# One cast and the projected PSUM bank in place of a cast and a scaled copy, for the query and key parts

## The chip, the core and the metric

The kernel runs on one core of a Trainium2 chip. A core has a matrix engine (TensorE, PE in the rows), a vector engine (VectorE, DVE), an engine for activation functions (ScalarE, ACT), a general-purpose engine (GpSimd, POOL) and an engine that only issues DMAs here (SyncE, SP). They run at the same time, each through its own list of instructions, and wait for one another by semaphores. SBUF is the working memory, PSUM the memory that TensorE writes: eight banks of 128 partitions x 512 floats. The metric is the time of one execution on the device in microseconds (us), as the median of several runs.

## What is computed

The input is `x`, 8 batches of 512 tokens of 128 numbers. Two layers follow each other, each with a normalisation before and after and an addition of its input. Below is the first layer, cut to what the change touches; the second (eight experts of width 336 behind a router) is untouched.

```python
xn = rmsnorm(x, norm1_w)
q = (xn @ wq).reshape(B, S, 16, 8)          # and k, v likewise: 16 heads of 8
qI = (xn @ idx_wq).reshape(B, S, 4, 64)     # index queries, 4 heads of 64
kI, wI = xn @ idx_wk, xn @ idx_ww
idx_scores = einsum('bth,bths->bts', wI, relu(einsum('bthd,bsd->bths', qI, kI)))
_, topi = top_k(where(causal, idx_scores, NEG), 64)       # 64 keys for each token
scores = where(allowed(topi) & causal, einsum('bhtd,bhsd->bhts', q, k) / sqrt(8), NEG)
x = x + (softmax(scores) @ v) @ wo
xn2 = rmsnorm(x, norm2_w)                                 # 4 experts of width 512, the best 2 for each token
out = x + sum over experts of weight * (gelu(xn2 @ w1 + b1) @ w2 + b2)
```

## The kernel before

All order is written by hand: each engine has a program of its own, and each wait is written out. A batch is worked on as a whole: 512 tokens are the columns, 128 features the partitions. The function `body(b, tail, ahead, front)` of each engine does one batch of the first layer: its attention, its experts, and in the gaps of these the work of later batches. `tail` is the last normalisation of batch b-1, `ahead` the ranking, keys and queries of batch b+1, `front` the first normalisation and the index projections of batch b+2. Batch 0 is written out with a prologue ahead of it, batches 1 to 5 are a loop, batches 6 (no `front`) and 7 (no `ahead`) are written out. Then comes the second layer.

TensorE multiplies fast in a rounded 32-bit format, called `F32R` in the code. For full accuracy a number is split into a high part in that format and a low part, the rest. For products of two such numbers the kernel computes each query or key in a layout that holds it two or three times: the projection writes the same numbers into several blocks of rows of one bank, and a *part* is then assembled from the bank so that some rows hold the high part and some the low part. There are 12 parts a batch (`NSPLIT`), 96 in all: n = 0 to 3 index queries (`qi`), 4 to 7 keys (`k_g`), 8 to 11 queries (`q_g`). `split_bank(n)` names the PSUM bank that TensorE projects part n into: a bank of V or M for 0 to 3, 10 and 11, of S for 4 to 7, V for 8 and S again for 9.

In the kernel before, ScalarE reads the bank twice for each part (`parts`, lines 453 to 461): a copy that rounds it into `kq_t` (line 459), and an activation that writes a copy, with a scale and a bias of its own for each row, into `kq_u` (line 460). The second sets the semaphore `split_tu`. VectorE then (`assemble`, lines 739 to 744) computes `kq_t` x column + `kq_u` with one instruction (line 743) and sets `split_done`. `kq_t` and `kq_u` have two buffers each, so ScalarE waits for the assembly two parts back. The bank is free as soon as ScalarE is done, so TensorE waits on `split_tu` wherever it writes such a bank again: before the index projections 2 and 3 and the index keys (lines 1133 to 1139), before the query projection into S (1158), before the transposes of the mask (1168), before the first hidden blocks and expert sums that share the banks (1291, 1300), before the normalisation transposes of batch b+2 (1331), and once in the prologue (1366).

The other lines of which the prediction speaks: on VectorE 720 (the normalisation of `front`, four instructions), 767, 779, 781 and 789 (ranking of keys: weighted sum, eight largest, replace them, mask), 813 and 818 (an expert's sum times its weight from the bank, then added in SBUF), 798 (row maxima of the scores); on GpSimd 394 (the low part of a hidden block, `h_lo`) and 380 (four copies of the mask of batch b+1, at the end of `body`); on ScalarE 543 (GELU of a hidden block, twice) and 550 (the expert weights). On VectorE, `body` runs in this order: attention, first assemblies, gates, part 9, two rounds of ranking, parts 10 and 11, three more rounds, line 789, line 720, expert sums 0 to 3, with parts 0 to 3 of batch b+2 around expert sum 2. On TensorE the 16 blocks of the experts run in one chain: hidden block n+3 follows expert sum n, and expert 2 needs the bank that VectorE's line 813 of expert 0 has read.

## Time and profile before

| | before |
|---|---|
| median of 3 runs | 1656.79 us (1654.15 to 1664.13) |
| profiled execution | 1659.24 us, span 1657.4 us |
| TensorE, matmuls busy | 1389.7 us (84%) |
| VectorE busy | 1225.0 us (74%) |
| ScalarE busy | 858.9 us (52%) |
| GpSimd busy | 497.7 us (30%) |
| mean granted TensorE clock | 0.918 of full speed |
| chain that ended last | PE 38%, DVE 34%, issue 12%, ACT 6%, POOL 5% |

The span is the time from the first to the last instruction in the trace of one profiled execution; the execution's own time has a little more around it. The granted clock is the TensorE clock that the chip allowed, as a share of 2.4 GHz: it has two levels, 1.0 and 0.5, and a value between is a mixture over the stretch. Busy shares are means over stages with different limits; what an edit is worth is read at the place where it stands, from what waits there. In the rows, a bracket behind an instruction is the time that its engine was idle before it and what ended that idleness.

### The profile page before, as it was taken

To read this page: it belongs to the slowest core of one execution; us is meant where nothing else is said; L and a number is where in the kernel's file an instruction comes from. 1 tells how busy PE (TensorE), PEld (TensorE's weight loads), DVE (VectorE), ACT (ScalarE), POOL (GpSimd) and SP (SyncE) were. 2 spreads that over 40 slices of the span, in tenths; PEclk is the share of its full clock that TensorE was granted. 3 is DMA by queue.
4 is the path that set the end of the run, shared out by engine and by line. 5 is a ranking of instruction groups with operands and counts; after the bars stand their busy time and mean duration, and the time that the engine had idled before them with its cause. 6 is when DMAs were issued, how large, how long until landed. Compare 5 with 4: busy or idle time off the path is not lost.

```text
span 1657.4 us, 23055 instructions
## 1 busy us (share of the span) xinstructions
PE 1389.7 (84%) x7248; PEld 932.2 (56%) x7248; DVE 1225.0 (74%) x2637; ACT 858.9 (52%) x1486; POOL 497.7 (30%) x391
## 2 busy tenths in 40 slices
PE   3458888888888888888888898888499999999997
PEld 2334565564565455456556555445377667666765
DVE  5978878877877886886887787523767867877775
ACT  3224754573574474475457357345355555555553
POOL 4000150060051033015006006005345545544554
PEclk8579999999988998998998999888699999999999
DMA  4000000000000000000000003000000000000000
GB/s 141 12 2 14 12 2 15 2 13 7 7 13 7 7 13 1 13 13 1 13 0 13 8 8 113 7 8 1 17 1 8 7 1 7 7 1 7 7 7 7
DMA packets 14936, 22.38 MB, mean 14 GB/s; under 512 B 7040, under 2 KB 7808, under 8 KB 14208
## 3 DMA queue, kind: packets, MB, share of 16 engines
q1 hardware_dynamic: 14848, 21.43, 4.5%
q8 instruction: 29, 0.48, 0.1%
q14 instruction: 59, 0.48, 0.1%
HBM read 10.66 MB, written 2.10 MB: 8 GB/s over the span
## 4 chain that ended last, share of the span: by engine, by line
PE 38%; DVE 34%; issue 12%; ACT 6%; POOL 5%; DMA 2%; SPq 2%; DVEq 1%; POOLq 0%; ACTq 0%
DVE sc_sb L781 5%; DVE nm L798 5%; PE S L1194 5%; DVE m L779 4%; PE S L1195 4%; PE S L1103 3%; PE S L1105 3%; PE S L1104 3%; DVE sc_sb L767 3%; POOL h_lo L394 3%; PE S L1215 2%; PE V L1103 2%; DVE gu_sb L1042 2%; PE S L1216 2%; PE V L1226 2%
## 5 line engine op out<-in xcount | busy, mean ns | idle before, releaser
L424 POOL TENSOR_TENSOR h_lo<-hs_sb,h_hi 128x512 fp32r<-128x512 f32 x168 | 219.8, 1308 | 234.3 <-ACT h_hi L630 233.8
L494 ACT ACTIVATE scratch<-S 128x1024 f32<-128x1024 f32 (+3 forms) x256 | 173.1, 703 | 194.8 <-PE S L1216 191.8
L798 DVE TENSOR_REDUCE nm<-S 128x2 f32<-128x256 f32 (+3 forms) x256 | 202.7, 821 | 74.5 <-PE S L1195 63.5
L394 POOL TENSOR_TENSOR h_lo<-scratch,h_hi 128x512 fp32r<-128x512 f32 x128 | 170.0, 1337 | 131.5 <-ACT scratch L543 127.8
L1194 PE MATMUL S<-bad,nbig 128*128 128x384 bf16 (+3 forms) x512 | 169.9, 343 | 46.4 <-DVE nm L798 26.3
L1195 PE MATMUL S<-k_g,q_m 128*128 128x384 f32 (+3 forms) x512 | 200.8, 478 | 0.0
L1042 DVE TENSOR_TENSOR gu_sb<-sg_sb,S 128x512 f32<-128x512 f32 x168 | 114.8, 683 | 107.2 <-PE S L1105 65.2
L1216 PE MATMUL S<-q_m,k_g 128*128 128x256 f32 (+3 forms) x512 | 180.5, 430 | 0.0
L1215 PE MATMUL S<-badT,nbig 128*128 128x256 bf16 (+3 forms) x512 | 150.5, 309 | 12.8 <-DVE nm L798 6.5
L622 ACT ACTIVATE sg_sb<-S 128x512 f32<-128x512 f32 x168 | 100.3, 597 | 115.9 <-PE S L1105 115.4
L386 POOL TENSOR_TENSOR ve<-ms,rms_eps 128x4 f32<-128x4 f32 x8 | 4.2, 520 | 504.5 <-ACT aoT L528 504.5
L630 ACT CAST h_hi<-hs_sb 128x512 fp32r<-128x512 f32 x168 | 103.5, 616 | 98.7 <-DVE hs_sb L1050 96.6
L779 DVE MAX8 m<-sc_sb 128x8 f32<-128x128 f32 (+3 forms) x256 | 126.4, 494 | 8.1
L1194 PEld LDWEIGHTS S<-bad,nbig 128*128 128x128 bf16 x512 | 53.8, 105 | 124.6 <-DVE nm L798 57.0
L781 DVE MATCH_REPLACE8 sc_sb<-m,sc_sb 128x128 f32<-128x128 f32 (+3 forms) x256 | 121.7, 475 | 0.0
L1050 DVE TENSOR_TENSOR hs_sb<-gu_sb,M 128x512 f32<-128x512 f32 x168 | 115.4, 687 | 6.7
L1215 PEld LDWEIGHTS S<-badT,nbig 128*128 128x128 bf16 x512 | 49.2, 96 | 121.5 <-issue 51.0
L1195 PEld LDWEIGHTS S<-k_g,q_m 128*128 128x128 f32 x512 | 117.3, 232 | 0.1
L543 ACT ACTIVATE h_hi<-S,sm 128x512 fp32r<-128x512 f32 x128 | 89.2, 697 | 34.2 <-PE S L1105 31.2
L1216 PEld LDWEIGHTS S<-q_m,k_g 128*128 128x128 f32 x512 | 101.1, 200 | 0.3
L1103 PE MATMUL V<-h_hi,down_hi 128*128 128x512 f32 x168 | 99.1, 590 | 1.0 <-POOL h_lo L424 1.0
L1226 PE MATMUL V<-scratch,v_aug 128*32 128x512 f32 (+3 forms) x1024 | 92.4, 445 | 0.0
(242 smaller groups left out, 3347.7 us busy)
## 6 DMA issues: line engine op xcount, KB each, us to landing
q_m<-q_g SPq DMA_DIRECT2D x128, 64.0 KB, 2.0
x_all<-in_x SPq DMA_DIRECT2D x8, 256.0 KB, 2.7
scratch<-in_w SPq DMA_DIRECT2D x2, 1024.0 KB, 5.9
q_m<-nmT SPq DMA_DIRECT2D x128, 2.0 KB, 1.7
out<-yout SPq DMA_DIRECT2D x8, 256.0 KB, 2.0
stage<-in_gate SPq DMA_DIRECT2D x1, 1344.0 KB, 5.6
stage<-in_up SPq DMA_DIRECT2D x1, 1344.0 KB, 8.9
stage<-in_down SPq DMA_DIRECT2D x1, 1344.0 KB, 11.7
```

The source lines that it names most:

```text
L394: nc.gpsimd.tensor_tensor(h_lo[:, n % HR, :], h_sb[:, n % HR, :], h_hi[:, n % HR, :].bitcast(F32), ALU.subtract).then_inc(lo_ready.sem, 1)
L424: nc.gpsimd.tensor_tensor(h2_lo[:, r, :], hs_sb[:, r, :], h2_hi[:, r, :].bitcast(F32), ALU.subtract).then_inc(lo2_ready.sem, 1)
L494: nc.scalar.activation(probs[:, e % 4, :, 0:w], S[:, 2 * p:2 * p + 2, 0:w], ACT.Exp, scale=SCALE)\
L779: st.add(nc.vector.max(m8[:, :], sc))
L781: st.add(nc.vector.match_replace(sc, m8[:, :], sc, MARK))
L798: nc.vector.tensor_reduce(nm[:, g, i, 2 * p:2 * p + 2], S[:, 2 * p:2 * p + 2, 0:n_i], AX.X, ALU.max, negate=True).then_inc(max_done.sem, 1)
L1042: nc.vector.tensor_tensor(gu_sb[:, n % 2, :], sg_sb[:, n % 2, :], S[:, 2 + n % 2, :], ALU.mult)\
L1103: nc.tensor.matmul(dst, w_hi, r_hi, start=first, stop=False)
L1194: nc.tensor.matmul(S[:, r, 0:n_i], nbig[:, :], bad[:, i, 0:n_i], start=True, stop=False)
L1195: last = nc.tensor.matmul(S[:, r, 0:n_i], q_m[:, g % 2, r, P * i:P * i + P], k_g[:, g, 0:n_i], start=False, stop=True)
L1215: nc.tensor.matmul(S[:, r, 0:w], nbig[:, :], badT[:, j, P * j:T], start=True, stop=False)
L1216: last = nc.tensor.matmul(S[:, r, 0:w], k_g[:, g, P * j:P * j + P], q_m[:, g % 2, r, P * j:T], start=False, stop=True)
```

## The change

ScalarE now reads the bank once for each part: a rounding copy into `kq_t`, which for the key parts (n = 4 to 7) is an activation with a bias, since the row of ones that belongs to them has to come from somewhere. It sets `split_hi`. `kq_u` is gone; `kq_t` has four buffers, so ScalarE waits for the assembly four parts back. VectorE's one instruction takes the bank itself as its second tensor: `kq_t` x column + bank, with other columns. Since VectorE is now the last to read the bank, every wait of TensorE on `split_tu` becomes a wait on `split_done`.

```diff
-C_GW = C_SPLIT + 9
+C_GW = C_SPLIT + 4
...
-        split_ps, split_tu, split_done = sig("split_ps", NSPLIT), sig("split_tu", NSPLIT), sig("split_done", NSPLIT)
+        split_ps, split_hi, split_done = sig("split_ps", NSPLIT), sig("split_hi", NSPLIT), sig("split_done", NSPLIT)
...
-        kq_t = sb("kq_t", [P, 2, T])
+        kq_t = sb("kq_t", [P, 4, T])
...
-        kq_u = sb("kq_u", [P, 2, T])
...
             def parts(b, n):
-                c = C_SPLIT + 3 * (0 if n < HI else 1 if n < HI + G else 2)
-                src = split_bank(n)
+                src, hi = split_bank(n), kq_t[:, n % 4, :].bitcast(F32R)
                 act.wait_ge(split_ps.sem, split_ps.at(b, n + 1))
-                if n >= 2:
-                    act.wait_ge(split_done.sem, split_done.at(b, n - 1))
-                nc.scalar.copy(kq_t[:, n % 2, :].bitcast(F32R), src)
-                nc.scalar.activation(kq_u[:, n % 2, :], src, ACT.Identity, bias=sm1[:, c + 2:c + 3],
-                                     scale=sm1[:, c + 1:c + 2]).then_inc(split_tu.sem, 1)
+                if n >= 4:
+                    act.wait_ge(split_done.sem, split_done.at(b, n - 3))
+                if HI <= n < HI + G:
+                    ins = nc.scalar.activation(hi, src, ACT.Identity, bias=sm1[:, C_SPLIT + 3:C_SPLIT + 4])
+                else:
+                    ins = nc.scalar.copy(hi, src)
+                ins.then_inc(split_hi.sem, 1)
...
             def assemble(b, n):
-                c = C_SPLIT + 3 * (0 if n < HI else 1 if n < HI + G else 2)
+                c = C_SPLIT + (0 if n < HI else 1 if n < HI + G else 2)
                 dst = qi[:, n, :] if n < HI else (k_g if n < HI + G else q_g)[:, (n - HI) % G, :]
-                dve.wait_ge(split_tu.sem, split_tu.at(b, n + 1))
-                nc.vector.scalar_tensor_tensor(dst, kq_t[:, n % 2, :], sm1[:, c:c + 1], kq_u[:, n % 2, :], ALU.mult, ALU.add)\
+                dve.wait_ge(split_hi.sem, split_hi.at(b, n + 1))
+                nc.vector.scalar_tensor_tensor(dst, kq_t[:, n % 4, :], sm1[:, c:c + 1], split_bank(n), ALU.mult, ALU.add)\
                   .then_inc(split_done.sem, 1)
...
                 if n >= 2:
-                    pe.wait_ge(split_tu.sem, split_tu.at(b, n - 1))
+                    pe.wait_ge(split_done.sem, split_done.at(b, n - 1))
                 project(split_bank(n), QI + P * n).then_inc(split_ps.sem, 1)
 
             def index_keys(b):
-                pe.wait_ge(split_tu.sem, split_tu.at(b, HI - 1))
+                pe.wait_ge(split_done.sem, split_done.at(b, HI - 1))
                 project(V[:, 1, :], KI).then_inc(ki_ps.sem, 1)
...
                 elif n == HI + G + 1:
-                    pe.wait_ge(split_tu.sem, split_tu.at(b, HI + G))
+                    pe.wait_ge(split_done.sem, split_done.at(b, HI + G))
...
-                pe.wait_ge(split_tu.sem, split_tu.at(b, NSPLIT))
+                pe.wait_ge(split_done.sem, split_done.at(b, NSPLIT))
...
-                        pe.wait_ge(split_tu.sem, split_tu.at(b + 1, HI + 1 + n))
+                        pe.wait_ge(split_done.sem, split_done.at(b + 1, HI + 1 + n))
...
-                        pe.wait_ge(split_tu.sem, split_tu.at(b + 1, HI + G + 1 + e))
+                        pe.wait_ge(split_done.sem, split_done.at(b + 1, HI + G + 1 + e))
...
-                            pe.wait_ge(split_tu.sem, split_tu.at(b + 1, NSPLIT))
+                            pe.wait_ge(split_done.sem, split_done.at(b + 1, NSPLIT))
                             norm_transpose(b + 2)
...
-            pe.wait_ge(split_tu.sem, NSPLIT)
+            pe.wait_ge(split_done.sem, NSPLIT)
             x_front(1)
...
     one = lambda m: col(np.where(m, 1.0, 0.0).astype(np.float32))
-    sign = lambda hi, lo: col((np.where(hi, 1.0, 0.0) - np.where(lo, 1.0, 0.0)).astype(np.float32))
     k_lo, q_lo, i_lo = part == 1, part == 2, np.arange(P) >= DI
-    split = np.concatenate([sign(~i_lo, i_lo), one(i_lo), one(rows < 0),
-                            sign((part == 0) | (part == 2), k_lo), one(k_lo), one(rows == 3 * DH),
-                            sign(part < 2, q_lo), one(q_lo), one(rows < 0)], 1)
+    ones = rows == 3 * DH
+    split = np.concatenate([-one(i_lo), one(ones) - one(k_lo), -one(q_lo), one(ones)], 1)
 ```

Two places show how the rows stand. On VectorE, inside the loop over batches, at the head of the expert stage: from part 9 (bank S) to parts 10 (bank V) and 11 (bank M), with ranking rounds between them.

```order
-L743 SCALAR_TENSOR_TENSOR q_g<-kq_t,sm,kq_u 128x512 [waits split_tu] x2
+L743 SCALAR_TENSOR_TENSOR q_g<-kq_t,sm,S 128x512 [waits split_hi]
+L779 MAX m<-sc_sb 128x8 [waits dve_step]
+L781 MATCH_REPLACE sc_sb<-m,sc_sb 128x512 [waits dve_step]
+L779 MAX m<-sc_sb 128x8 [waits dve_step]
+L781 MATCH_REPLACE sc_sb<-m,sc_sb 128x512 [waits dve_step]
+L743 SCALAR_TENSOR_TENSOR q_g<-kq_t,sm,V 128x512 [waits split_hi]
+L743 SCALAR_TENSOR_TENSOR q_g<-kq_t,sm,M 128x512 [waits split_hi]
```

The first line is the old pair of parts 10 and 11; the order of the instructions is the same in both kernels, and each assembly now names a PSUM bank (S, V, M) where it named `kq_u`.

On ScalarE, at the end of the loop's body: the last GELU block between the index parts of batch b+2. Before:

```order
L459 CAST kq_t<-M 128x512 [waits split_ps]
L460 ACTIVATE kq_u<-M,sm 128x512
L543 ACTIVATE h_hi<-S,sm 128x512 [waits down_done,up_ps]
L543 ACTIVATE scratch<-S,sm 128x512
L456 REGISTER_ALU
L459 CAST kq_t<-V 128x512 [waits split_done,split_ps]
L460 ACTIVATE kq_u<-V,sm 128x512
L456 REGISTER_ALU
L459 CAST kq_t<-M 128x512 [waits split_done,split_ps]
L460 ACTIVATE kq_u<-M,sm 128x512
```

And now:

```order
L460 CAST kq_t<-M 128x512 [waits split_ps]
L543 ACTIVATE h_hi<-S,sm 128x512 [waits down_done,up_ps]
L543 ACTIVATE scratch<-S,sm 128x512
L454 REGISTER_ALU
L460 CAST kq_t<-V 128x512 [waits split_ps]
L454 REGISTER_ALU
L460 CAST kq_t<-M 128x512 [waits split_ps]
```

The three activations into `kq_u` are gone, the GELU block stands right behind a cast, and the later casts no longer wait on `split_done`. TensorE's instructions stand in the same order; only the semaphores named above differ.

## Rows read from the trace of the kernel before

**Rows 1.** Page, busy us of each engine (share of the span) x instructions.

```profile
PE 1389.7 (84%) x7248; PEld 932.2 (56%) x7248; DVE 1225.0 (74%) x2637; ACT 858.9 (52%) x1486; POOL 497.7 (30%) x391
```

**Rows 2.** One line's instructions, 743: duration min/median/max in ns, first and last start.

```profile
L743 DVE SCALAR_TENSOR_TENSOR q_g<-kq_t,sm,kq_u x32: 740/752/1774, 76.3 to 1012.3; 128x512 fp32r<-128x512 f32 x32
```

**Rows 3.** Timeline, VectorE, 310 to 380 us: start, duration, instruction.

```profile
341.18 3.39 DVE L743 SCALAR_TENSOR_TENSOR q_g<-kq_t,sm,kq_u 128x512 fp32r<-128x512 f32 x2
...
349.64 3.17 DVE L720 TENSOR_SCALAR xn<-x_all,mvx,rsx 128x128 f32 x4
...
369.26 0.74 DVE L813 SCALAR_TENSOR_TENSOR scratch<-S,sm,scratch 128x512 f32<-128x512 f32 x1
370.03 1.53 DVE L818 TENSOR_TENSOR scratch<-scratch 128x512 f32<-128x512 f32 x1
```

**Rows 4.** Timeline, GpSimd, 310 to 380 us.

```profile
339.81 5.91 POOL L394 TENSOR_TENSOR h_lo<-scratch,h_hi 128x512 fp32r<-128x512 f32 x4
...
365.60 1.29 POOL L394 TENSOR_TENSOR h_lo<-scratch,h_hi 128x512 fp32r<-128x512 f32 x1 [3.06 <-ACT scratch L543]
366.85 4.16 POOL L380 TENSOR_TENSOR bad<-bad_next,one 128x128 bf16<-128x128 bf16 x4
```

**Rows 5.** Lines 813, 732 and 818 alone: duration min/median/max in ns.

```profile
L813 DVE SCALAR_TENSOR_TENSOR scratch<-V,sm,scratch x16: 736/744/753, 218.8 to 1151.8; 128x512 f32<-128x512 f32 x16
...
L732 DVE SCALAR_TENSOR_TENSOR xt_lo<-M,sm,xt_hi x8: 749/750/752, 17.7 to 896.2; 128x512 fp32r<-128x512 f32 x8
...
L818 DVE TENSOR_TENSOR scratch<-scratch x24: 691/1532/1656, 224.0 to 1158.5; 128x512 f32<-128x512 f32 x24
```

**Rows 6.** Timeline, TensorE, 353 to 373 us.

```profile
353.60 0.49 PE L1103 MATMUL V<-h_hi,w_hi 128*128 128x512 f32 x1 [1.66 <-DVE scratch L813]
...
362.21 0.40 PE L1105 MATMUL M<-xt_hi,proj_lo 128*128 128x512 f32 x1
...
364.53 0.40 PE L1103 MATMUL V<-xt_hi,proj_hi 128*128 128x512 f32 x1
...
365.68 0.39 PE L1105 MATMUL M<-xt_hi,proj_lo 128*128 128x512 f32 x1
...
367.53 0.40 PE L1105 MATMUL S<-h_hi,w_lo 128*128 128x512 f32 x1
...
371.62 0.65 PE L1109 MATMUL M<-ident,scratch 128*128 128x128 f32 x4 [2.99 <-DVE scratch L818]
```

**Rows 7.** Timeline, ScalarE, 310 to 380 us.

```profile
361.94 0.59 ACT L459 CAST kq_t<-V 128x512 fp32r<-128x512 f32 x1 [0.77 <-PE V L1105]
362.43 0.78 ACT L460 ACTIVATE kq_u<-V,sm 128x512 f32<-128x512 f32 x1
363.10 0.59 ACT L459 CAST kq_t<-M 128x512 fp32r<-128x512 f32 x1
```

**Rows 8.** Line 813, who waited for it: us in total, times.

```profile
  PE V L1103: 4.9, 3
```

**Rows 9.** Windows: stretch, length, PE busy (x instructions), granted clock, DMA share, GB/s.

```profile
339.90:343.90 4.00, 2.77 (x14) 1.00 0.21 50
...
371.90:375.90 4.00, 2.26 (x22) 0.75 0.01 2
...
475.10:479.10 4.00, 3.19 (x11) 0.65 0.18 44
```

**Rows 10.** Timeline, TensorE and GpSimd, 985 to 1035 us (the seventh batch).

```profile
1014.35 0.39 PE L1310 MATMUL M<-badT,esel 128*128 128x512 bf16 x1 [0.81 <-ACT badT L550]
...
1031.40 2.75 POOL L380 TENSOR_TENSOR bad<-bad_next,one 128x128 bf16<-128x128 bf16 x4
```

**Rows 11.** Timeline, VectorE and TensorE, prologue.

```profile
49.77 1.55 DVE L743 SCALAR_TENSOR_TENSOR k_g<-kq_t,sm,kq_u 128x512 fp32r<-128x512 f32 x2
...
94.07 2.19 DVE L743 SCALAR_TENSOR_TENSOR q_g<-kq_t,sm,kq_u 128x512 fp32r<-128x512 f32 x2
...
83.96 1.12 PE L1109 MATMUL M<-ident,xn 128*128 128x128 f32 x4 [1.36 <-ACT kq_u L460]
```

## The prediction, made before the changed kernel ran

> **What bounds the kernel now.** I read the busy table first: TensorE is busy for 84% of the span and VectorE for 74%, ScalarE for 52% [rows 1]. No engine is full, so a saving counts only where the chain runs through the engine that is relieved. The changed instructions stand in the first layer, in the 55 us of each batch that hold the experts; six of eight batches run the whole pattern. I read those 55 us engine by engine in the batch that ends at 373 us.
>
> Line 743, the assembly of one part, takes 752 ns in the median of its 32 `q_g` instances, yet up to 1774 ns [rows 2]. The long ones come in pairs: at 341.18 us two of them take 3.39 us [rows 3], while GpSimd runs four subtractions back to back from 339.81 us [rows 4]. Both instructions read two SBUF tensors. The other VectorE operations with a scalar column and two tensors, lines 813 and 732, read one tensor from PSUM and one from SBUF; their slowest instance is 753 ns [rows 5]. One of them, at 369.26 us, lies inside the GpSimd copies that run for 4.16 us from 366.85, and takes 0.74 all the same, while the SBUF-only addition of line 818 behind it takes 1.53 [rows 3, 4]; alone it takes 0.69 [rows 5]. So what is slow is a second SBUF input while GpSimd reads SBUF.
>
> VectorE has hardly a gap between that pair and line 813, for which TensorE then has waited 1.66 us [rows 6]. At the batch's end the order is ScalarE copy, VectorE assembly, line 813, line 818, TensorE transpose, and before that transpose TensorE has been idle for 2.99 us, because of line 818 [rows 6].
>
> **The change, part by part.** *ScalarE* loses one activation of about 0.78 us for each of 96 parts; from the start of one to the next instruction are 0.67 us [rows 7], so 64 us of an engine that mostly waits, which is no gain in itself. The key parts (32 of 96) now take a biased activation in place of the copy. No row shows it; it lies between the copy's 0.59 and the 0.78 of the activation with bias and scale [rows 7], and I take 0.7. Either way it is hidden, since key parts are ready before VectorE comes to them.
>
> *VectorE* keeps 96 assemblies, now with one input from PSUM. I price them at 0.744, by line 813, the nearest row; the bounds are the extremes of lines 813 and 732, 0.736 and 0.753 [rows 5].
>
> Against this stands a rule of the Trainium skill (VectorE: DVE Perf Modes, "The TRN2 errata"): it gives a PSUM source 120 fixed cycles against 58 for an SBUF source, which as an estimate from that page at 0.96 GHz is 65 ns more for each assembly. The trace disagrees: 744 to 750 ns with a PSUM input, 752 without [rows 2, 5]. By the page, some 40 assemblies on the path would cost 2.6 us of the sum below; by the rows nothing.
>
> *TensorE* waits for the assembly (`split_done`) where it waited for ScalarE. Behind that wait stand the next projection and all expert products. Inside a batch the waits are met early: the third index projection starts at 364.53, and needs the first assembly, which follows the activation that ends at 363.21, so ends near 364.0 today [rows 6, 7]. With four buffers in place of two, ScalarE hardly waits for assemblies any more.
>
> *Term 1, before expert 2.* The pair falls from 3.39 to 2 x 0.744 = 1.49, so VectorE comes to line 813 about 1.9 us sooner. TensorE waits there in three batches, 4.9 us together [rows 8]. In the other three its granted clock is half for a while before this place (0.65 over 4 us in one of them, 1.00 at the like place of a batch that waits [rows 9]), and TensorE itself is as late as VectorE. I take 4.9. Bounds: 0, if the four normalisations of line 720 (3.17 us, held up by GpSimd too [rows 3]) give it back; 10, if all six gain 1.66.
>
> *Term 2, the batch's end.* The first cast runs from 361.94 to 362.53 and the assembly starts there, not behind the second activation, which ends at 363.21. The second projection ends at 362.61, so its cast ends near 363.25 and its assembly at 364.0; line 813 to 364.75 and line 818, which GpSimd's subtraction at 365.60 no longer meets, to 365.45. The fourth projection ends at 366.07 and the third 0.7 before it; casts end at 366.0 and 366.7, assemblies at 366.8 and 367.5 [rows 3, 4, 6, 7]. The last line 813 needs TensorE's last expert product, which ends at 367.93: it starts there, not at 369.26. The addition behind it issues at 368.7 and meets GpSimd's four mask copies. These take 2.75 us where only one assembly-like instruction is beside them [rows 10], so from 366.85 they end near 369.6; with its own 0.69 the addition ends at 370.2, not at 371.56. That is 1.4 us, in six batches 8.4. Bounds: 0.2 each if the copies still take 4.16 us, 2.3 each if the addition comes in ahead of the last copy: 1 to 14. Late next is the same transpose, now behind the expert product.
>
> *Term 3, the seventh batch* has no projections for a later batch, and ScalarE is the late one: TensorE waits 0.81 us for its copy of line 550 [rows 10]. Three dropped activations before it bring ScalarE 3 x 0.67 = 2.0 us forward. Between 0.8 and 2.0 I take 1.1, nearer the wait that is seen. The lower bound of this term is 0.
>
> *Term 4, the prologue.* VectorE ranks without a gap there; its four pairs of assemblies take from 1.55 us (the first) to 2.19 us (the last) [rows 11], and would take 1.49. The first three save about 1.0, if they grow evenly. The last saves 0.7, but loses more: TensorE's transposes at 83.96, done today while VectorE ranks, must then wait for that last assembly, which ends at 96.26 today; their 1.12 us and a hand-over of about 0.1 fall into the open [rows 11]. That is 0.5 lost, net 0.4 gained (rounded down). Bounds -0.6 and 1.0.
>
> The eighth batch and the second layer have no such parts. Sum: 4.9 + 8.4 + 1.1 + 0.4 = 14.8 us; the bounds add up to 0.4 and 27. The profiled execution took 1659.24 us (span 1657.4, with 1.84 around it): 1644.4. It was 2.45 above the median of 1656.79, against which the same sum gives 1642.0. I predict 1643.
>
> **The rivals.**
> *A, TensorE's clock gains too.* It is 0.75 over the 4 us after 371.9 [rows 9], behind the 2.99 us of idleness that term 2 halves, and half for a time in three batches before expert 2. If much of this came back, 1 us at each of six starts and 1.6 in each of three batches, up to 10.8 more, the time would be 1633. Against it: TensorE still waits 1.6 us there, and then for VectorE's first maximum.
> *B, only part of it arrives.* VectorE gives its time back where lines 720 and 789 meet GpSimd at another phase, or the mask copies stay long. Term 1 would be 0 and term 2 six times 0.5: 1659.2 - 4.5 = 1655 at worst, about 1651 half way. For it: line 720's 3.17 us for four instructions [rows 3].
> *C, the stall is not from the second SBUF input* and the change doesn't do what it says: the pairs stay at 3.39, term 1 goes and half of term 2 stays: 1653.5. Against it: the 0.74 at 369.26 [rows 3].
> *D, slower: the bank costs VectorE.* The bank is read on VectorE's chain, and TensorE may not refill it before. The path holds about 52 assemblies: four at the head of seven batches, twelve in the prologue, two at each of six ends. If each took more than 0.744 + 14.8/52 = 1.03 us, the gain would be gone; at 1.3 us the time is 1659.2 + 0.27 x 52 = 1673. Against it: no row of this kind is over 0.753 [rows 5].
>
> **How the numbers follow.** Forecast (1637 to 1649) 0.55; A 0.17; B and C together 0.22; D 0.06. The range 1630 to 1655 takes in all but D and the tails of A and B, about 0.13. A measurement of this kernel tells about 1% from no change; 1% under the median is 1640.2. Faster by over 1%: all of A and 0.4 of the forecast, 0.39. Slower by over 1% (1673.4): half of D, 0.03. Same: 0.58.
>
> **What would show it.** The pair of line 743 near 1.45 us with GpSimd running; TensorE's wait for line 813 gone from the table of waits; its idleness before the last transposes about 1.6 us, not 2.99; that transpose 1.4 us sooner after the last expert product. If assemblies take over 0.8 us, D is at work. If the pair is short and the waits for lines 813 and 818 stay, it is B. If the stages gain more than VectorE's chain does, the clock rows will show A.

## The result, and the profile after

The changed kernel takes 1634.03 us in the median of four runs (1629.30 to 1636.46), the kernel before 1656.76: a ratio of 0.985 with a 95% interval of 0.982 to 0.988, faster by 1.2 to 1.8%. The forecast was 1643, the range 1630 to 1655. The profiled execution took 1631.75 us (span 1629.9); against that of before that is 27.5 us, where the sum had 14.8.

The busy line of the page of the changed kernel, which answers to [rows 1]:

```profile
PE 1375.7 (84%) x7248; PEld 920.9 (57%) x7248; DVE 1205.0 (74%) x2637; ACT 800.2 (49%) x1390; POOL 478.6 (29%) x391
```

ScalarE lost 59 us, VectorE 20, and GpSimd 19, although none of GpSimd's instructions changed. That last drop is the first sign that the two engines had held each other up.

Line 743 in the changed kernel, three of its six groups (duration min/median/max in ns), for [rows 2]:

```profile
L743 DVE SCALAR_TENSOR_TENSOR k_g<-kq_t,sm,S x32: 736/740/743, 49.6 to 967.9; 128x512 fp32r<-128x512 f32 x32
L743 DVE SCALAR_TENSOR_TENSOR qi<-kq_t,sm,M x16: 741/748/749, 24.7 to 877.8; 128x512 fp32r<-128x512 f32 x16
L743 DVE SCALAR_TENSOR_TENSOR q_g<-kq_t,sm,V x16: 736/737/740, 75.6 to 979.6; 128x512 fp32r<-128x512 f32 x16
```

No assembly takes over 0.75 us; the longest took 1.77. The same batch as in [rows 3] on VectorE's timeline (start, us, instruction) of the changed kernel:

```profile
333.62 0.74 DVE L743 SCALAR_TENSOR_TENSOR q_g<-kq_t,sm,V 128x512 fp32r<-128x512 f32 x1
334.28 0.74 DVE L743 SCALAR_TENSOR_TENSOR q_g<-kq_t,sm,M 128x512 fp32r<-128x512 f32 x1
...
340.09 3.06 DVE L720 TENSOR_SCALAR xn<-x_all,mvx,rsx 128x128 f32 x4
343.07 0.74 DVE L813 SCALAR_TENSOR_TENSOR scratch<-V,sm,scratch 128x512 f32<-128x512 f32 x1
...
358.08 0.75 DVE L813 SCALAR_TENSOR_TENSOR scratch<-S,sm,scratch 128x512 f32<-128x512 f32 x1 [0.25 <-PE S L1105]
358.87 1.42 DVE L818 TENSOR_TENSOR scratch<-scratch 128x512 f32<-128x512 f32 x1
```

The pair takes 1.40 us in place of 3.39. Line 720 still takes 3.06. The last line 813 now waits for TensorE (0.25). TensorE in that batch, for [rows 6], and who waited for line 813, for [rows 8]:

```profile
333.16 0.50 PE L1103 MATMUL V<-h_hi,w_hi 128*128 128x512 f32 x1 [2.37 <-POOL h_lo L393]
...
357.65 0.39 PE L1105 MATMUL S<-h_hi,w_lo 128*128 128x512 f32 x1
...
360.34 0.66 PE L1109 MATMUL M<-ident,scratch 128*128 128x128 f32 x4 [1.60 <-DVE scratch L818]
```

```profile
  PEld V L1103: 0.3, 1
```

TensorE's wait for line 813 ahead of expert 2 is gone, and its idle time before the transposes is 1.60 us, not 2.99. What the forecast had not looked at is GpSimd. Its timeline in the batch before the change and after it:

```profile
322.02 0.60 POOL L386 TENSOR_TENSOR ve<-ms,rms_eps 128x4 f32<-128x4 f32 x1 [58.48 <-ACT aoT L528]
...
337.77 2.07 POOL L374 TENSOR_TENSOR rsx<-vex,mhalf 128x8 f32<-128x8 f32 x1 [2.23 <-DVE vex L714]
```

```profile
316.10 0.20 POOL L385 TENSOR_TENSOR ve<-ms,rms_eps 128x4 f32<-128x4 f32 x1 [58.45 <-ACT aoT L528]
...
330.23 1.64 POOL L373 TENSOR_TENSOR rsx<-vex,mhalf 128x8 f32<-128x8 f32 x1 [2.23 <-DVE vex L714]
...
356.99 2.76 POOL L379 TENSOR_TENSOR bad<-bad_next,one 128x128 bf16<-128x128 bf16 x4
```

A tiny addition on the way to the gates takes 0.20 us in all eight batches, where seven had 0.48 to 0.60; it stands beside part 4's assembly. The power that stands ahead of expert sum 2 takes 1.64 instead of 2.07. What stood beside it when it started, at 337.77, was part 9's assembly and not the pair, which began at 341.18 [rows 3], after the power's end at 339.84:

```profile
337.61 0.74 DVE L743 SCALAR_TENSOR_TENSOR q_g<-kq_t,sm,kq_u 128x512 fp32r<-128x512 f32 x1
```

The mask copies take 2.76 instead of 4.16 [rows 4].

The table adds up stages over the profile, from start times on the timeline. W to Z and the attention are sums over batches 0 to 5. The second column of each kernel is a second profile (the first and second experiments below).

| stage, us | before | before, second | changed | changed, second |
|---|---|---|---|---|
| prologue and first attention, to the first line 851 | 186.6 | 185.9 | 185.2 | 185.6 |
| W: line 851 to part 9's assembly, x6 | 102.4 | 101.2 | 97.3 | 98.9 |
| X: part 9 to the first line 813, x6 | 90.1 | 90.4 | 78.2 | 78.2 |
| Y: line 813 to expert 2's first product, x6 | 6.2 | 5.1 | 6.2 | 6.2 |
| Z: that product to line 917, x6 | 112.9 | 113.4 | 102.4 | 102.4 |
| line 917 to the next line 851 (attention), x6 | 494.7 | 494.3 | 491.4 | 493.2 |
| from the seventh line 851 to the end | 664.5 | 667.8 | 669.2 | 667.8 |

In the means of the two columns the change brings 0.9 in the prologue, 3.7 in W, 12.1 in X, -0.6 in Y, 10.8 in Z, 2.2 in the attention and -2.4 in the rest: 26.7 us. X and Z repeat to 0.6 us. The last row is almost all untouched code and moves by 3 us from one profile to the next.

### The profile page after: what moved, and what is told of

It is laid out like the page before. It is cut to its first block, busy times and chain, and to the rows that moved or that the text cites. A ratio compares the mean times of both kernels' runs of the same rounds, so it can differ in the third digit from the quotient of the medians.

```text
span 1629.9 us, 22943 instructions
## 1 busy us (share of the span) xinstructions
PE 1375.7 (84%) x7248; PEld 920.9 (57%) x7248; DVE 1205.0 (74%) x2637; ACT 800.2 (49%) x1390; POOL 478.6 (29%) x391
## 4 chain that ended last, share of the span: by engine, by line
PE 40%; DVE 29%; issue 13%; POOL 6%; ACT 5%; DMA 3%; SPq 2%; DVEq 0%; POOLq 0%; ACTq 0%
DVE nm L798 5%; PE S L1194 4%; DVE sc_sb L781 4%; PE S L1103 4%; DVE m L779 4%; PE S L1105 4%; PE S L1104 4%; POOL h_lo L393 4%; PE S L1195 4%; DVE sc_sb L767 3%; PE V L1103 3%; PE S L1215 3%; DVE gu_sb L1042 2%; PE S L1216 2%; PE V L1226 2%
## 5 line engine op out<-in xcount | busy, mean ns | idle before, releaser
L1194 PE MATMUL S<-bad,nbig 128*128 128x384 bf16 (+3 forms) x512 | 164.8, 334 | 50.8 <-DVE nm L798 28.9
L393 POOL TENSOR_TENSOR h_lo<-scratch,h_hi 128x512 fp32r<-128x512 f32 x128 | 166.4, 1309 | 123.0 <-ACT scratch L543 121.5
L1195 PE MATMUL S<-k_g,q_m 128*128 128x384 f32 (+3 forms) x512 | 193.9, 465 | 0.0
L385 POOL TENSOR_TENSOR ve<-ms,rms_eps 128x4 f32<-128x4 f32 x8 | 1.6, 200 | 504.8 <-ACT aoT L528 504.8
L779 DVE MAX8 m<-sc_sb 128x8 f32<-128x128 f32 (+3 forms) x256 | 126.5, 494 | 8.1
L1194 PEld LDWEIGHTS S<-bad,nbig 128*128 128x128 bf16 x512 | 52.3, 102 | 126.8 <-DVE nm L798 58.0
L781 DVE MATCH_REPLACE8 sc_sb<-m,sc_sb 128x128 f32<-128x128 f32 (+3 forms) x256 | 121.7, 476 | 0.0
L1195 PEld LDWEIGHTS S<-k_g,q_m 128*128 128x128 f32 x512 | 112.4, 222 | 0.1
L543 ACT ACTIVATE h_hi<-S,sm 128x512 fp32r<-128x512 f32 x128 | 88.4, 691 | 37.9 <-PE S L1105 34.3
L1103 PE MATMUL V<-h_hi,down_hi 128*128 128x512 f32 x168 | 97.6, 581 | 1.0 <-POOL h_lo L423 1.0
```

What stands on the lines that cost most here:

```text
L393: nc.gpsimd.tensor_tensor(h_lo[:, n % HR, :], h_sb[:, n % HR, :], h_hi[:, n % HR, :].bitcast(F32), ALU.subtract).then_inc(lo_ready.sem, 1)
L779: st.add(nc.vector.max(m8[:, :], sc))
L781: st.add(nc.vector.match_replace(sc, m8[:, :], sc, MARK))
L1103: nc.tensor.matmul(dst, w_hi, r_hi, start=first, stop=False)
L1194: nc.tensor.matmul(S[:, r, 0:n_i], nbig[:, :], bad[:, i, 0:n_i], start=True, stop=False)
L1195: last = nc.tensor.matmul(S[:, r, 0:n_i], q_m[:, g % 2, r, P * i:P * i + P], k_g[:, g, 0:n_i], start=False, stop=True)
```

## The experiments

Three theories. *Operand*: what VectorE's second SBUF tensor cost, beside GpSimd's work, is the gain. *ScalarE*: the 59 us off ScalarE, or its freer buffers, are the gain. *Clock*: the profile after had luck with half-clock stretches.

**The changed kernel again.** No edit. 

> The changed kernel once more, unaltered. Three theories of the 8 us beyond the forecast are told apart by which parts repeat. Operand theory (VectorE's chain is shorter wherever its second tensor no longer lies in SBUF): from line 851 to the start of the first line 813 again 29.0 to 29.8 us in each of batches 0 to 5, from expert 2's first product to the last addition again 1.5 to 2.0 us shorter than before. Clock theory (the profiled execution was lucky: the half-clock stretch ahead of expert 2 came in one of six batches, where it came in three before): it comes in two to four of six now and those batches are 1 us longer. Second layer, untouched: 544 us in the first profile of it, 540.5 in that of before; anywhere from 540 to 545 if this is chance. Time 1630 to 1637.

Measured: 1631.37 us, ratio 0.983 (0.982 to 0.985); the median over both sets of four is 1632.1, and later figures are set against it. The stages repeat (table), and in both profiles TensorE was late at half clock in one batch of six. So the extra gain is no luck of one profile.

**The kernel before again.** No edit. 

> The kernel before once more, for a second look at its clock. Theory that VectorE's line 813 sets expert 2's start in all six batches, and that TensorE's half-clock stretches ahead of it only hide the wait: from part 9 to the first line 813 15.0 us in all six again, expert 2's first product 0.86 us behind the start of line 813 in at least four of six, whatever batches run at half clock; the six stretches from line 851 to line 917 add up to 309 to 314 us. Theory of the prediction (TensorE is the late one in about half): in three of six the product starts 1 us or more behind that. The seventh batch, the eighth and the second layer together: 664 to 669 us by chance, as in the other profiles. Time 1652 to 1664.

Measured: 1659.99 us. Who waited for line 813:

```profile
  PE V L1103: 5.5, 6
```

In this profile TensorE waits for line 813 in all six batches, in three for 1.6 us and in three, which ran at half clock ahead of it, for 0.2. In the profile that the forecast read it was three waits and three batches at half clock. So half clock ahead of expert 2 in three of six is usual for this kernel. But in all six batches here the product starts 0.79 to 0.87 us behind the start of line 813: VectorE set the start in each of them, as this run's first theory had it, and half clock brought TensorE only to 0.2 us ahead of VectorE. The prediction's theory, that TensorE is the late one in half of the batches, was borne out by one batch in the first profile (1.92 us behind the start of line 813) and by none in this one.

**Two buffers in place of four.**

```diff
-        kq_t = sb("kq_t", [P, 4, T])
+        kq_t = sb("kq_t", [P, 2, T])
-                if n >= 4:
-                    act.wait_ge(split_done.sem, split_done.at(b, n - 3))
+                if n >= 2:
+                    act.wait_ge(split_done.sem, split_done.at(b, n - 1))
```

> The changed kernel with two buffers of the cast in place of four, so that ScalarE waits for the assembly two parts back as before. Operand theory: the buffers are not part of the gain, 1632 to 1637, with some waits of ScalarE for line 743 again. Buffer theory (ScalarE no longer held up is what made the expert stage shorter): ScalarE's waits of 11.8 us in total return and the time goes up by 3 us or more, to 1637 to 1642.

Measured: 1633.35 us. The buffers are no part of the gain that can be told: 1.3 us, within the spread of the runs (1629.26 to 1643.82). The runs below that put something back into the changed kernel use two.

**ScalarE's activation put back.** `cond` is true for every part here; `zeros` and `ones` are columns of constants.

```diff
+        kq_u = sb("kq_u", [P, 2, T])
-                ins.then_inc(split_hi.sem, 1)
+                (nc.scalar.activation(kq_u[:, n % 2, :], src, ACT.Identity, bias=zeros, scale=ones) if cond else ins).then_inc(split_hi.sem, 1)
```

> ScalarE's second activation is put back (it fills a buffer that nobody reads, and sets the semaphore), two buffers each; VectorE still reads the bank. Operand theory: the pairs stay at 0.74 + 0.74 us, the start of the first line 813 stays at 29 to 30 us behind line 851, and only the batch's end loses 0.67 us (the first assembly follows the second activation again): 6 x 0.67 and under 1 us in the prologue, 1637 to 1640. ScalarE theory (the 59 us taken off ScalarE are the gain): back to 1648 to 1657.

Measured: 1648.65 us, ratio 0.993 (0.991 to 0.995). The expectation missed: 16.5 us lost, not 5 to 8. By its time alone the run lies where the ScalarE theory was put (1648 to 1657). Stage X stays at 78.2, as the operand theory says, and Z grows by 4.1, which is 6 x 0.68. The rest was overlooked. TensorE in the prologue, this kernel and then the changed one:

```profile
105.65 0.79 PE L1103 MATMUL V<-xt_hi,proj_hi 128*128 128x512 f32 x1 [0.86 <-DVE qi L743]
109.44 0.79 PE L1103 MATMUL V<-xt_hi,proj_hi 128*128 128x512 f32 x1 [0.86 <-DVE qi L743]
113.25 0.29 PE L1194 MATMUL S<-bad,nbig 128*128 128x128 bf16 x1 [0.41 <-ACT badT L511]
```

```profile
102.69 0.80 PE L1103 MATMUL V<-xt_hi,proj_hi 128*128 128x512 f32 x1 [0.18 <-DVE qi L743]
105.64 0.50 PE L1103 MATMUL V<-xt_hi,proj_hi 128*128 128x512 f32 x1 [0.70 <-DVE qi L743]
108.60 0.23 PE L1194 MATMUL S<-bad,nbig 128*128 128x128 bf16 x1 [1.06 <-ACT badT L511]
```

With two ScalarE instructions ahead of each assembly for which TensorE now waits, the first attention starts 4.65 us later, and the whole first stage is 5.8 longer. So TensorE's moved wait is cheap only because the activation went. Stage Y grows by 2.9 us, with more batches at half clock. The 7.5 us that this profile adds in the attention were not traced; it is the longest of its four runs (1655.99).

**The same, and VectorE reads the copy.**

```diff
-  sm1[:, c:c + 1], split_bank(n), ALU.mult, ALU.add)
+  sm1[:, c:c + 1], kq_u[:, n % 2, :] if cond else split_bank(n), ALU.mult, ALU.add)
```

> As the run with ScalarE's activation put back, but VectorE takes its second tensor from that SBUF copy; so only the place of the operand differs between the two, and only TensorE's later waits differ from the kernel before. Operand theory: the pair of parts 10 and 11 takes 3.4 us again, GpSimd's addition of line 385 0.60 us again in place of 0.20, the time goes back to 1650 to 1658. ScalarE theory: the same time as the run with the activation put back, within 2 us.

Measured: 1664.42 us, 15.8 above the run that differs in the operand alone. VectorE's pair, and GpSimd's line 385:

```profile
344.50 3.38 DVE L743 SCALAR_TENSOR_TENSOR q_g<-kq_t,sm,kq_u 128x512 fp32r<-128x512 f32 x2
```

```profile
L385 POOL TENSOR_TENSOR ve<-ms,rms_eps x8: 200/598/605, 191.5 to 1121.3; 128x4 f32<-128x4 f32 x8
```

Stage X is 90.1 again: the operand theory. The time is 6 us above the range that was set for it, since this kernel is also 0.34% (0.16 to 0.52%) slower than the kernel before, about 5.6 us. Of these the prologue holds 3.2 (189.4 us against 186.2); that all of it is the price of TensorE's moved waits is argued, as these are the main difference that is left. In medians: the operand 15.8, the activation 16.5, the moved waits -5.8 (1664.42 against 1658.58): 26.5. So neither theory has the whole gain. The operand is worth 15.8 by itself; dropping the activation is worth as much in a kernel with the moved waits, and pays for these.

**Parts 10 and 11 alone put back** (`cond` is `n >= HI + G + 2`, in both edits above). 

> The changed kernel with parts 10 and 11 alone put back: ScalarE writes their second copy and VectorE reads it from SBUF (two buffers each); all other parts read the bank. Theory that the gain ahead of expert 2 is VectorE's in all six batches (not in the three that waited before): the pair takes 3.4 us, part 9's assembly to the first line 813 is 15.1 us instead of 13.0, and the time is 6 x 2.0 longer, 1642 to 1647. The prediction's theory, that TensorE is the late one in about half of the batches: 3 x 1.7 = 5 us, 1636 to 1639. GpSimd's line 385 stays at 0.20 us.

Measured: 1644.68 us, 12.6 lost. VectorE and TensorE in the second batch:

```profile
334.33 2.96 DVE L743 SCALAR_TENSOR_TENSOR q_g<-kq_t,sm,kq_u 128x512 fp32r<-128x512 f32 x2
...
345.44 0.74 DVE L813 SCALAR_TENSOR_TENSOR scratch<-V,sm,scratch 128x512 f32<-128x512 f32 x1
```

```profile
346.31 0.49 PE L1103 MATMUL V<-h_hi,w_hi 128*128 128x512 f32 x1 [1.66 <-DVE scratch L813]
```

Stage X grows from 78.2 to 87.9 and the wait of 1.66 us is back; X and Y together lose 8.6, which is all that the profiled execution lost (1640.58, 8.5 above 1632.1). The pair is worth all six batches, not three. But it takes 2.96 us and not the expected 3.4, and part 9 to line 813 is 14.7, not 15.1. The missing 0.43 us is part 9's assembly, which reads the bank here: GpSimd's power beside it stays short in all six batches, and its subtractions start sooner against the pair.

```profile
330.94 1.64 POOL L373 TENSOR_TENSOR rsx<-vex,mhalf 128x8 f32<-128x8 f32 x1 [2.23 <-DVE vex L714]
```

**Key parts 4 to 7 alone put back** (`cond` is `HI <= n < HI + G`). 

> The changed kernel with the key parts 4 to 7 alone put back (second copy by ScalarE, read from SBUF). Theory that part 4's assembly holds up GpSimd's small addition of line 385, which stands on the way to the gates: 0.60 us again in place of 0.20, the first maximum of the gates (line 872) 0.4 us later in the best batches (8.55 us behind line 851, not 8.15), 7 x 0.4 and up to 1 us in the prologue, 1635 to 1638. Rival: that addition became short because ScalarE or the clock changed; then it stays at 0.20 and the time at 1630 to 1635.

Measured: 1634.85 us; the total alone tells nothing (2.8 above 1632.1, just inside the rival's range). The row does:

```profile
L385 POOL TENSOR_TENSOR ve<-ms,rms_eps x8: 198/598/605, 188.9 to 1092.2; 128x4 f32<-128x4 f32 x8
```

And the gates' first maximum comes 8.55 us behind line 851 in the best batches, 8.15 without the edit. So part 4's assembly held GpSimd up by 0.4 us, and GpSimd the gates.

**Index parts 0 to 3 alone put back** (`cond` is `n < HI`). 

> The changed kernel with the index parts 0 to 3 alone put back (second copy by ScalarE, read from SBUF, two buffers). The prediction's theory of the batch's end: from expert 2's first product to the last addition of line 917 18.7 us again, not 17.1, of which 0.67 is ScalarE's activation ahead of the first assembly (seen with ScalarE's load alone put back) and the rest the assemblies that meet the mask copies; 6 x 1.6 = 9.8 us. In the prologue TensorE's waits behind the two ScalarE instructions and the assembly return, 4 us as with ScalarE's load put back. Together 1644 to 1649. Rival: the end is worth only the 0.67 (4 us) and the prologue 4: 1639 to 1642. From part 9 to the first line 813 it stays at 13.0 us.

Measured: 1652.22 us, 20 lost, more than either theory had. The end of the second batch on VectorE:

```profile
366.13 1.77 DVE L743 SCALAR_TENSOR_TENSOR qi<-kq_t,sm,kq_u 128x512 fp32r<-128x512 f32 x2
367.83 0.74 DVE L813 SCALAR_TENSOR_TENSOR scratch<-S,sm,scratch 128x512 f32<-128x512 f32 x1
368.60 1.53 DVE L818 TENSOR_TENSOR scratch<-scratch 128x512 f32<-128x512 f32 x1
```

Stage Z grows by 9.3 to 111.7 and the prologue by 5.8 to 191.2, as expected. Another 5.5 are in stage Y, which the edit does not touch. Windows of 6 us on TensorE's way to expert 2, from 3.2 us behind the start of part 9's assembly (length, busy us of PE, PEld, DVE, ACT and POOL, then the granted clock): the third batch of this kernel, then the third and the fourth of the changed one.

```profile
473.37:479.37 6.00, 6.00 (x22) 4.13 (x23) 5.83 (x12) 2.72 (x5) 3.64 (x3) 0.73 0.09 22
```

```profile
462.89:468.89 6.00, 5.89 (x26) 3.97 (x27) 5.83 (x12) 4.18 (x8) 4.77 (x4) 1.00 0.09 22
592.46:598.46 6.00, 6.00 (x22) 4.12 (x23) 5.83 (x12) 2.87 (x5) 3.66 (x3) 0.76 0.09 22
```

Five of six batches ran half of this stretch at half clock here, and TensorE, not VectorE, was then late by 1.3 us each; in the changed kernel it was one (the last row). So 5.5 of the 20 us are the clock's in one profile of this kernel; why it fell in these five stays open. The three partial runs lose 12.6, 2.8 and 20.1 us, 35.5 together, which is more than the 26.5 of the whole change, so they can't be added up.

**GpSimd's subtractions cut to 64 columns, in the kernel before.** This kernel leaves out the low part of the other 448 columns of each hidden block, which stays zero, so the experts' sums are less exact.

```diff
-  nc.gpsimd.tensor_tensor(h_lo[:, n % HR, :], h_sb[:, n % HR, :], h_hi[:, n % HR, :]...
+  nc.gpsimd.tensor_tensor(h_lo[:, n % HR, 0:64], h_sb[:, n % HR, 0:64], h_hi[:, n % HR, 0:64]...
```

> The kernel before, with GpSimd's subtractions of line 394 cut to 64 of 512 columns (the rest of the low part is left at zero, so the experts' sums are less exact). If the long pair of line 743 at the head is GpSimd's work beside it, the pair takes 1.5 us in place of 3.4 and line 720's four take under 1.6 in place of 3.3, while line 743 still reads two SBUF tensors. If it is something else (a wait between the two, the semaphore, ScalarE's writing), the pair stays near 3.4. The last line 818 meets the mask copies, which are not cut, and may stay at 1.5. Time, with less waiting for GpSimd too: 1625 to 1645.

Measured: 1631.21 us (one run). VectorE in the second batch:

```profile
338.06 0.80 DVE L743 SCALAR_TENSOR_TENSOR q_g<-kq_t,sm,kq_u 128x512 fp32r<-128x512 f32 x1
339.10 0.75 DVE L743 SCALAR_TENSOR_TENSOR q_g<-kq_t,sm,kq_u 128x512 fp32r<-128x512 f32 x1 [0.24 <-ACT kq_u L460]
...
344.92 1.24 DVE L720 TENSOR_SCALAR xn<-x_all,mvx,rsx 128x128 f32 x4
```

With two SBUF tensors still read, the assemblies take 0.80 and 0.75 us, and line 720's four 1.24. It is GpSimd's work beside them that makes them long, line 720 too, which reads one SBUF tensor.

**Power later, line 813 ahead of line 720.** The changed kernel with:

```diff
-LAG1, NORM_AT, WT_AT = 3, 2, 2
+LAG1, NORM_AT, WT_AT = 3, 4, 2
...
-                if front:
-                    norm_apply(b + 2)
                 expert_out(b, 0)
                 if front:
+                    norm_apply(b + 2)
                     norm_split(b + 2)
...
-                        if n == 8:
+                        if n == 9:
```

> The changed kernel with GpSimd's power for the next normalisation after four blocks in place of two (NORM_AT 4), VectorE's first expert sum (line 813) ahead of line 720, and TensorE's transposes of that normalisation one block later. In the changed kernel TensorE waits 2.4 us for GpSimd ahead of expert sum 2, and then comes to expert 2 just when line 813 is done, so both have to be earlier for a gain. If these two are all that stands there: the wait goes, expert 2 starts up to 2.4 us sooner in six batches, 1618 to 1628. If VectorE's ranking ahead of it is the limit, or the later transposes hold TensorE, the wait moves: 1630 to 1638.

Measured: 1624.13 us, ratio 0.979 (0.975 to 0.982), about 8 below the changed kernel. Stage X falls from 78.2 to 60.3, since line 720 now stands behind line 813, but Y rises to 11.5 because TensorE is now the late one. X and Y together fall by 12.6; W is 102.2 in this profile, 4.1 above the changed kernel's mean.

**Power later alone.** `NORM_AT` 4, no other edit. 

> The changed kernel with NORM_AT 4 alone, VectorE's order unchanged: GpSimd makes the low parts 2 and 3 ahead of the power. Theory that VectorE's line 813 and TensorE's sums reach expert 2 together in the changed kernel: TensorE's 2.4 us ahead of expert sum 2 are gone, and come back as a wait of 2 us for line 813 ahead of expert 2; 1629 to 1636. Rival: the wait ahead of sum 2 alone is what costs: 1620 to 1626, as with both edits.

Measured: 1624.06 us, the same, which I had not expected; the rival's range (1620 to 1626) has it. The wait did come back at line 813, as the theory said:

```profile
  PE V L1103: 11.4, 6
```

W to Z together are 282.6, 1.6 and 3.1 below the two profiles of the changed kernel; no batch ran at half clock ahead of expert 2. The rest of the 8 us lies in stages that vary as much between other profiles. The intervals of the two ratios (0.974 to 0.982, and 0.982 to 0.985) touch, so how much of the 8 is this edit's is not settled.

**Mask copies earlier too.** On the kernel with both edits:

```diff
                 for n in range(N1):
...
+                    if ahead and front and n == N1 - 1:
+                        move_mask(b + 1)
                     pool.wait_ge(h_ready.sem, h_ready.at(b, n + 1))
...
-                if ahead:
+                if ahead and not front:
                     move_mask(b + 1)
```

> As the run with the power later and line 813 ahead of line 720 (1624), and GpSimd's four mask copies moved ahead of the last block's subtraction, into 2.85 us in which GpSimd waits for ScalarE there. The last addition of line 818 then meets no GpSimd work. If the copies are what is left of the tail's price: that addition takes 0.69 us in place of 1.41, six times 0.7 = 4 us, 1618 to 1622. If the copies (2.75 us) make the last subtraction late, TensorE waits for it ahead of sum 15 and the gain is lost: 1622 to 1627.

Measured: 1615.27 us (1610.85 to 1625.01), ratio 0.974 (0.968 to 0.979), the shortest of all. GpSimd and VectorE at the end of the second batch:

```profile
347.76 2.75 POOL L379 TENSOR_TENSOR bad<-bad_next,one 128x128 bf16<-128x128 bf16 x4
350.62 1.59 POOL L395 TENSOR_TENSOR h_lo<-scratch,h_hi 128x512 fp32r<-128x512 f32 x1
```

```profile
354.05 0.69 DVE L820 TENSOR_TENSOR scratch<-scratch 128x512 f32<-128x512 f32 x1
```

The last addition takes 0.69 us in place of 1.41, and stage Z is 99.4, 2.8 below the kernel with both edits. That is under the 4.3 that six times 0.72 would give: the last subtraction ends behind the copies and takes 1.59 us instead of 1.30, and TensorE waits for it. The median is below the expected range (1618 to 1622) and 8.9 under the kernel with both edits; only the 2.8 are traced to this edit, and the four runs spread over 14 us.

## Why the prediction was right, and where it was not

**What bounds.** Right, and now shown: cutting GpSimd's work makes the pair short with two SBUF tensors, and moving one tensor to PSUM makes it short beside GpSimd's full work. The Trainium skill (SBUF — State Buffer, "Who interferes with whom") says that a VectorE instruction with two SBUF inputs contends with a GpSimd instruction that reads SBUF, and that one with at most one SBUF input does not, outside VectorE's two-port modes. The trace agrees for the pair: 3.39 against 1.40 us. A single SBUF tensor is no safeguard by itself: line 720 has one, and takes 3.06 us beside GpSimd's subtractions and 1.24 with these cut.

**Price of an assembly.** 0.744 forecast, medians of 0.737 to 0.748 measured. By the rule of the Trainium skill that was weighed (VectorE: DVE Perf Modes, "The TRN2 errata") each would be, as an estimate, 65 ns longer; the trace disagrees again. With the 52 assemblies that rival D puts on the path, the estimate from that page would have been 3.4 us, where the prediction has 2.6 for 40. Rival D falls.

**Term 1, before expert 2: the step that failed.** The place and the pair's price were right, the size was not: "I take 4.9", with an upper bound of 10. From part 9's assembly to expert 2's first product (X and Y) six batches gained 11.5 us, more than that bound.

- In the three that had waited 1.6 us the gain is 2.1 each, 6.3. The pair gives 1.67, as the run with the pair alone put back shows. The other 0.43 is part 9's assembly, which the prediction did not count: it held up GpSimd's power, for which expert sum 2 waits, so TensorE's own way to expert 2 became shorter too.
- The three at half clock were set at nothing since "TensorE itself is as late as VectorE". But line 813 set the start there as well in all but one, with TensorE 0.05 to 0.22 us ahead, and the same power stands on TensorE's way. The one batch that still runs at half clock takes 15.1 us there instead of 15.9, so 0.8 each, 2.4.
- The other 2.8 are what is left: two batches that no longer run at half clock, and one in the first profile of before that took 16.7. That is a piece of rival A; whether the change drives the clock there or only moves it is not shown.

**A term that was missing.** Part 4's assembly met GpSimd's small addition: 0.28 us on the way to the gates in the first batch and 0.40 in the others, 2.3 in six batches; the other 1.4 of stage W is not separated from the granted clock at the gates. The argument asked only what GpSimd does to VectorE, not what VectorE does to GpSimd; part 9's assembly and the power are the same omission.

**Term 2, the batch's end.** Right in mechanism and size. From the end of the last expert product to the transposes it was 3.69 us [rows 6] and is 2.30: 1.39, with 1.4 forecast. The copies take 2.76 (2.75 forecast), and line 818 ends 2.25 us behind the product (2.27 forecast). Stage Z gained 10.8 rather than 8.4. Of the other 2.4 about half lies ahead of that product's end and was not followed. The rest lies behind the start of the transposes: from there to line 917 it was 1.13 to 1.16 us, at a granted clock of 0.50 to 0.53, in two batches of the first profile of before and in three of the second; in the others it was 0.70 at 1.00, and in the changed kernel 0.69 in all.

**Term 3, the seventh batch.** Not seen. TensorE's wait for line 550 of 0.81 [rows 10] is gone from the table of waits, but the seventh batch as a whole takes 124.9 and 123.8 us, and 124.0 in both profiles of before. Over all kernels tried here it takes 119.6 to 125.4 us, so a term of 1.1 could not be told.

**Term 4, the prologue.** Forecast 0.4: the first attention starts at 108.60 instead of 109.00. That the index projections would lose over 4 us if ScalarE kept its activation was not seen; it did not matter for this change.

**ScalarE's activation.** The prediction called the 64 us that ScalarE loses "no gain in itself". Put back alone, the activation cost 16.5 us: 5.8 in the prologue and 4.1 in stage Z, both read from the trace, 2.9 in Y at half clock, and the rest not traced. In both places the assembly stands behind it, and TensorE or the batch's end waits for that.

**The rivals.** A's time came, 1633, but only in part by A's way. Granted clock over the span was 0.918 and 0.923 before, 0.927 and 0.924 after. Ahead of expert 2 the clock gave 2.8 us. The 4 us behind the transposes, 0.75 in [rows 9], now run at full clock in that batch:

```profile
360.62:364.62 4.00, 1.94 (x22) 1.48 (x20) 1.07 (x2) 1.41 (x4) 0.00 (x0) 1.00 0.01 2
```

In the other batches too the clock is higher there: 0.50 to 0.75 in all six before, in both profiles, and 1.00 in three and 0.69 to 0.73 in three after, in both profiles. The transposes themselves gained the 1.1 us of stage Z, and the attention behind them 2.2 us in six batches, whose cause was not traced. With the 2.8 that is 6.1 at most of the 10.8 that A had. Rival B did not come: line 789 takes 1.76 us instead of 0.69 in one batch of six, but line 720 then takes 2.08, and line 813 starts 0.1 us later. Rival C falls with the pair.

In sum: 14.8 forecast; 6.6 more before expert 2, 3.7 from W, 2.4 from Z, 2.2 from the attention, 0.5 from the prologue, less 1.1 of term 3 and 2.4 of drift in the rest: 26.7. The time measured lies outside the band of the forecast itself (1637 to 1649). The range has it because its lower end, 1630, left room for rival A's 10.8 us; at most 6.1 us of what the sum lacked came by A's way, and the rest by ways that were not foreseen. That the range held is in part luck.

## What to carry to other kernels

Where two engines hold each other up, price both: look at the tiny instructions of the other engine that stand on a path, not only at the long ones of the one that is edited. The wait that a profile shows is less than an edit can gain where the same edit also shortens the waiting engine's own way, or where half clock hides the wait; follow the chain between two fixed events instead (stage X repeated to 0.3 us in both kernels, and was the gain ahead of expert 2 to within 0.6, where the waits showed 4.9). And when an edit moves a wait to a later engine, try the move alone: the kernel here that differed from the one before mainly in that was 5.8 us longer, which the rest of the change paid back.

## What was unexpected on the chip

A GpSimd addition of 128x4 elements takes 0.20 us beside an assembly that reads the bank and 0.60 beside one with two SBUF tensors. In the second batch before the change it started at 322.02 and ended at 322.62, the assembly beside it at 322.57:

```profile
321.82 0.75 DVE L743 SCALAR_TENSOR_TENSOR k_g<-kq_t,sm,kq_u 128x512 fp32r<-128x512 f32 x1
```

The Trainium skill (SBUF — State Buffer, "SBUF: two separate sides") says of such a pair that whichever starts first holds the shared ports for its whole instruction and the other waits. These two ends, 0.05 us apart, agree. So does the power: it lost 0.43 us beside an assembly that ran for another 0.58 us behind its start, the addition 0.40 of 0.55.

TensorE's granted clock ahead of expert 2 differs between kernels that are edited elsewhere: with the index parts put back, five of six batches ran partly at half clock there, in the changed kernel one (in both profiles), in the kernel before three (in both), with the power later none. The counts of five and none come from one profile each, and what moves the clock stays open. These few microseconds per batch are as large as the effects that several of these runs were to measure.
